# One table value per load in the block loops of two expert mixtures, without compares of the value

## The chip, the cores and the metric

The kernel runs on one core of one Trainium2 chip. The metric is the device time of one execution in microseconds (us), as the median of several runs. Beside it there is one execution with a profile, from which the rows below were read. Times inside the profile count from the start of its span.

## The reference, cut to what matters

A decoder of six parts works on `x` of 128 sequences of 64 tokens with 128 features, 8192 tokens in all, each part adding its result to `x`: attention, cross attention, a mixture of experts, a linear attention, a masked attention, a second mixture of experts.

```python
x = x + _L0_ffn_ref(_layernorm(x), ...)   # 8 experts, 2 per token, hidden 256, gelu, biases
...
x = x + _L1_ffn_ref(_layernorm(x), ...)   # 16 experts, 4 per token, hidden 176, silu(gate) * up, a shared expert
```

Each token is sent to the 2 (4) experts that a router picks for it. An expert multiplies the token by its first weight, applies the activation, multiplies by its second weight; the results are weighted and summed per token. In the first mixture an expert takes no more than a given number of tokens; further ones count with weight zero.

## The kernel before, in words

Both mixtures are built by one function, `routed_experts`. While the routing is worked out, every pair of token and expert is written as a row into a table in device memory (`rows_dram`, `moe_slots` in the profile), each expert in its own region. The rows are then processed in blocks of 128 that belong to one expert: 136 blocks in the first mixture (8192 x 2 / 128 + 8), 272 in the second (8192 x 4 / 128 + 16). How many blocks an expert has depends on the data, so `tables_dve` computes three small integer tables of one value per block: `weights_at` (the column at which the block's expert weights begin), `bias_at` (the same for the biases, first mixture alone) and `row_at` (the block's first row). The engines read these values into registers and use them as addresses.

The loop over blocks is written out in full on every engine; the order on each engine is that of the program, and semaphores join the engines. On TensorE the step u does, in this order: the turn of block u (L1713, a transpose of the loaded rows), the turn of the activations of block u-3 (L1727), the second matmul of block u-4 (L1735), the first matmul of block u-1 (L1719). In the same step ScalarE copies the turned block u (L1743), applies the activation of block u-1 (L1748 gelu, or L1761 silu) and, in the first mixture, weighs the result of block u-4 (L1803); in the second it copies and weighs in one instruction at the head of the step (L1797). VectorE copies the turned activations of block u-3 (L1775), takes the target numbers and, in the first mixture, adds the bias to the result of block u-4 (L1785, L1790), then adds the bias to block u-1 (L1754), or multiplies by the silu (L1768).

SyncE (SP) issues the transfer of each block into one of eight buffers `XS` (L1707). It waits before it until the transfer four blocks earlier has landed, and until the block eight earlier has given up its buffer: its target taken and its result weighed (first mixture) or copied (second). GpSimd (POOL) writes each block's result to device memory with an indirect transfer (L1812), at most four in flight. `block_loaded`, `x_copied`, `h_ready`, `hT_copied`, `y_copied`, `weighed` and `target_ready` are the semaphores between these.

Before the change each of TensorE, VectorE (first mixture) and SP reads four values of its table at every fourth block with `read_at` (L1697): one load instruction (TENSOR_LOAD) for the four, and for each value one register instruction that compares it with its bounds (FUSED_REGOPS) and one assertion (SEQ_ASSERT). On TensorE this stands at the start of every fourth step, on VectorE at the end, on SP ahead of the block's waits. A few register instructions that turn a value into an address (L1707, L1719, L1735, L1754, L1790) are there for every block besides. In the profile an engine's own queue, in which such instructions run, has a q behind its name: PEldq, DVEq, SPq.

Of the kernel before, what the change touches and what calls it, by code (L numbers as in the profile page):

```python
# [20 lines left out]
def after(eng, sem, count):  # L21

    if isinstance(count, int) and count <= 0:
        return
    eng.wait_ge(sem, count)
# [1149 lines left out]
def routed_experts(st, tag, w, experts, picks, hidden, gated, scales_count, batches, capacity=None, out_dram=None,  # L1175
                   route_mem=None, own_mem=None):

    nc, sem = st.nc, lambda name: st.sem(f"{tag}_{name}")
    s = Engines()
    E, K = experts, picks  # L1180
# [5 lines left out]
    SPARE = E * REGION  # L1186
# [7 lines left out]
    STRIDE = w.stride  # L1194
# [8 lines left out]
    def sb(name, shape, dt=FP32):  # L1203
        return mem.enter_context(nc.sbuf_tensor(f"{tag}_{name}", shape, dt))
# [14 lines left out]
    count, blocks, blocks_i = sb("count", [128, E]), sb("blocks", [128, E]), sb("blocks_i", [128, E], INT32)  # L1219
# [5 lines left out]
    weights_at, row_at = sb("weights_at", [1, NB], INT32), sb("row_at", [1, NB], INT32)  # L1225
# [82 lines left out]
    def batch_pe(pe, g):  # L1308
        for x in range(batches[g][1] // 4):
            c = batches[g][0] // 4 + x  # L1310
            turn_rows_pe(pe, g, x, XT_BANK + c % 2, c - 1)
        if gated:
            after(pe, exp_done, g)
        else:
            after(pe, picked, LINKS * (g - 1) + 1)
        logits_pe(pe, g, LOGIT_BANK)

    def rank_pe(pe, g, bank):
        pe.wait_ge(picked, LINKS * g + PICKS_MADE)
        n = batches[g][1]  # L1320
        out = PS[:, bank, 0:n * E]
        pe.matmul(out, st.before_r[:, :].bitcast(R), flat(chosen)[:, 0:n * E].bitcast(R), start=True, stop=False)
        for d in range(1, n):
            pe.matmul(out[:, E * d:n * E], st.ones_r[:, :].bitcast(R), flat(chosen)[:, 0:E * (n - d)].bitcast(R),
                      start=False, stop=False)
        pe.matmul(out.rearrange("p (t e) -> p t e", e=E), st.ones_r[:, :].bitcast(R),
                  before_batch[:, :].unsqueeze(1).to_broadcast([128, n, E]).bitcast(R), start=False, stop=True)\
          .then_inc(ranked, 1)
# [41 lines left out]
    def count_pe(pe):  # L1370
        pe.wait_ge(picked, LINKS * BATCHES)
        pe.matmul(PS[:, RANK_BANK, 0:E], st.ones[:, :], before_batch[:, :], start=True, stop=True).then_inc(counted, 1)
# [185 lines left out]
    if beside:  # L1558
# [5 lines left out]
        for g, (first, n) in enumerate(batches):  # L1564
            u = starts[g] + AT_SCATTER
# [123 lines left out]
    def exists(b):  # L1689
        return 0 <= b < NB  # L1690

    AT_ONCE = 4

    def read_at(at, engine, table, b, last):

        if b % AT_ONCE == 0 and exists(b):
            values = nc.values_load_multi_w_load_instructions(table[0:1, b:b + AT_ONCE], engines=[engine],  # L1697
                                                              min_val=0, max_val=last)[1]
            at.update(zip(range(b, b + AT_ONCE), values))

    def load_sp(sp, b, at):
        i, x = divmod(b, BODY)
        c = x % FLIGHT
        after(sp, block_loaded[c], 16 * (2 * i + x // FLIGHT))
        after(sp, target_ready, b - XS_RING + 1)
        after(sp, y_copied if gated else weighed, b - XS_RING + 1)
        sp.dma_start(XS[:, x % XS_RING, :], rows_dram[bass.ds(at, 128), :]).then_inc(block_loaded[c], 16)  # L1707

    def turn_x_pe(pe, b):
        i, x = divmod(b, BODY)  # L1710
        pe.wait_ge(block_loaded[x % FLIGHT], 16 * (2 * i + x // FLIGHT + 1))
        after(pe, x_copied, b - 1)
        pe.transpose(PS[:, XT_BANK + x % 2, 0:128], XS[:, x % XS_RING, 0:DIM], st.ident[:, :]).then_inc(x_turned, 1)  # L1713

    def gate_up_pe(pe, b, at):
        x = b % BODY
        after(pe, x_copied, b + 1)
        after(pe, h_ready if gated else h_summed, b - 1)
        pe.matmul(PS[:, GU_BANK + x % 2, 0:WIDTH], xT[:, x % 2, :], expert_w[:, bass.ds(at, WIDTH)],  # L1719
                  start=True, stop=True).then_inc(gu_ready, 1)  # L1720

    def turn_h_pe(pe, b):
        i, x = divmod(b, BODY)
        after(pe, h_ready, b + 1)
        after(pe, hT_copied, b - 1)
        for first in PIECES:
            mm = pe.transpose(PS[:, HT_BANK + x % 2, first:first + 128], H[:, x % H_RING, first:first + 128], st.ident[:, :])  # L1727
        mm.then_inc(h_turned, 1)
# [126 lines left out]
    def pe(eng, start=None, start_count=0):  # L1855
        eng.wait_ge(start, start_count)
        if not beside:
            batch_pe(eng, 0)
            for g in range(BATCHES):
                rank_pe(eng, g, RANK_BANK)  # L1860
                if g + 1 < BATCHES:
                    batch_pe(eng, g + 1)
                if gated:
                    shared_pe(eng, g)
        count_pe(eng)
        eng.wait_ge(tables, TABLES)
        eng.wait_ge(w_loaded, 16 * len(w.parts))

        at = {}
        for u in range(NB + DOWN):  # L1870
            read_at(at, mybir.EngineType.PE, weights_at, u, (E - 1) * STRIDE)
            if exists(u):
                turn_x_pe(eng, u)
            if exists(u - TURN_H):
                turn_h_pe(eng, u - TURN_H)
            if exists(u - DOWN):
                down_pe(eng, u - DOWN, at.pop(u - DOWN))
            if exists(u - GU):
                gate_up_pe(eng, u - GU, at[u - GU])

    def act(eng):
        if not beside:
# [28 lines left out]
    def dve(eng):  # L1911
        if not beside:
            start_dve(eng)
            for g in range(BATCHES):
                for _ in batch_dve(eng, g, (LOGIT_BANK, RANK_BANK)):
                    pass
                if gated:
                    shared_dve(eng, g)
        tables_dve(eng)
        if not gated:  # L1920
            eng.wait_ge(bias_loaded, 32)
        at = {}
        for u in range(NB + DOWN):
            if exists(u - TURN_H):
                hT_dve(eng, u - TURN_H)
            if exists(u - DOWN):
                target_dve(eng, u - DOWN)
                if not gated:
                    y_dve(eng, u - DOWN, at.pop(u - DOWN))
            if exists(u - GU):  # L1930
                if gated:
                    gated_dve(eng, u - GU)
                else:
                    bias_dve(eng, u - GU, at[u - GU])
            if not gated:
                read_at(at, mybir.EngineType.DVE, bias_at, u, (E - 1) * 384)
        for m in range(GROUPS):
            combine_dve(eng, m)
        if out_dram is None:
            eng.wait_ge(stats_done, TILES)  # L1940
# [30 lines left out]
    def sp(eng, start, start_count, bias_drams=()):  # L1971
        eng.wait_ge(start, start_count)
        by_expert = expert_w[:, :].rearrange("p (e f) -> p e f", e=E)
        if hidden < PADDED:
            eng.wait_ge(inner_zeroed, 2)
        for rows_at, cols, src in w.parts:
            eng.dma_start(by_expert[rows_at, :, cols], src).then_inc(w_loaded, 16)
        for src, part in zip(bias_drams, (slice(0, hidden), slice(hidden, hidden + DIM))):
            eng.dma_start(bias[:, :, part], src.partition_broadcast(128)).then_inc(bias_loaded, 16)
        pads_sp(eng)  # L1980
        eng.wait_ge(padded, 16 * (E + 1))
        for c in range(ROWS_RING):
            eng.wait_ge(scattered[c], 16 * K * sum(n for _, n in batches[c::ROWS_RING]))
        eng.wait_ge(tables, TABLES)

        at = {}
        for b in range(NB):
            read_at(at, mybir.EngineType.SP, row_at, b, SPARE + (E - 1) * 128)
            load_sp(eng, b, at.pop(b))
        for c in range(FLIGHT):  # L1990
            eng.wait_ge(block_stored[c], 16 * NB // FLIGHT)
        for m in range(GROUPS):
            result_sp(eng, m)
            if out_dram is not None and m >= YL_RING:
                store_sp(eng, m - YL_RING)
        if out_dram is not None:
            for m in range(GROUPS - YL_RING, GROUPS):
                store_sp(eng, m)
            eng.wait_ge(stored, 16 * GROUPS)
# [522 lines left out]
```

## Time and profile before

| | us |
|---|---|
| median of 3 runs | 3443.82 |
| lowest, highest | 3439.39, 3446.66 |
| the profiled execution | 3444.95 |
| its span, first to last instruction | 3443.2 |
| TensorE busy (matmuls) | 2879.4 |
| VectorE busy | 2349.3 |
| ScalarE busy | 1831.0 |
| GpSimd busy | 1603.7 |

The busy times are sums over all six parts, and the share of an engine says little about one part. The two block loops lie from 1512 to 1748 us and from 2950 to 3376 us of the span. In the rows, "x136" is a count; a timeline row has start, length, engine, line and operation, and in brackets the idle time before it with the instruction that seems to have ended it.

### The profile page before, as it was taken

Reading aid. Unit: us, or ns where it says so; the run is one execution under the profiler, and the core shown is the slowest. Engines: PE = TensorE matmul, PEld = TensorE weight load, DVE = VectorE, ACT = ScalarE, POOL = GpSimd, SP = SyncE. Lnnn points to the kernel's source line nnn. Section 1 sums busy time; section 2 is a strip of 40 time slices with the busy share of each in tenths; the row PEclk is TensorE's granted clock in tenths of the full one; section 3 lists DMA queues with packets and bytes.
Section 4 is the critical chain, followed back from the end, with each engine's and each line's share of the span. In section 5 each row is a group of like instructions: output and inputs, shape, how many; then the busy total and the mean of one; then the engine's idle time right before and its main releaser. Section 6 shows DMA issues by size and latency. Waiting matters only on the chain.

```text
span 3443.2 us, 86048 instructions
## 1 busy us (share of the span) xinstructions
PE 2879.4 (84%) x27299; PEld 2272.9 (66%) x27299; DVE 2349.3 (68%) x6546; ACT 1831.0 (53%) x5347; POOL 1603.7 (47%) x1907
## 2 busy tenths in 40 slices
PE   4999979999999999947739998999965565699992
PEld 3666669999999999936626666666653333576671
DVE  6787756877777777756675665889875555544446
ACT  3555568778778778724524443455543231355551
POOL 2222143454554554345523332666636766566662
PEclk8999989999999999979968998899977777899996
DMA  7000000000000000032240000000011111333337
GB/s 205 14 12 12 7 10 6 6 16 15 14 14 13 15 14 11 15 104 76 76 127 2 0 0 11 22 22 24 18 56 49 48 47 51 90 86 86 87 85 266
DMA packets 183678, 157.81 MB, mean 46 GB/s; under 512 B 40944, under 2 KB 159168, under 8 KB 183232
## 3 DMA queue, kind: packets, MB, share of 16 engines
q1 hardware_dynamic: 158016, 101.54, 10.8%
q0 software_dynamic: 25344, 52.35, 4.7%
q8 instruction: 160, 2.62, 0.3%
q14 instruction: 158, 1.29, 0.1%
HBM read 89.79 MB, written 64.01 MB: 45 GB/s over the span
## 4 chain that ended last, share of the span: by engine, by line
PE 68%; DVE 16%; issue 7%; DMA 2%; ACT 2%; POOL 2%; DVEq 2%; SPq 1%; ACTq 0%; POOLq 0%
PE PS L636 6%; PE PS L605 6%; PE PS L1719 6%; PE PS L1735 5%; PE PS L614 3%; PE PS L203 3%; PE PS L227 3%; PE PS L213 2%; PE PS L941 2%; PE PS L1727 2%; PE PS L178 2%; PE PS L593 2%; PE PS L971 2%; PE PS L1713 2%; PE PS L955 2%
## 5 line engine op out<-in xcount | busy, mean ns | idle before, releaser
L1812 POOL DMA_INDIRECT moe_results<-moe_Y,moe_target x408 | 393.4, 964 | 303.1 <-ACT moe_Y L1803 120.3
L1515 POOL DMA_INDIRECT moe_slots<-moe_rows,moe_where x384 | 380.1, 990 | 189.5 <-issue 110.2
L689 ACT ACTIVATE cross_E<-PS,cross_neg_top 128x128 f32<-128x128 f32 x1024 | 362.0, 373 | 30.2 <-DVE cross_neg_top L749 29.8
L743 DVE TENSOR_REDUCE cross_top<-PS 128x4 f32<-128x512 f32 x256 | 176.8, 691 | 191.7 <-PE PS L605 190.0
L1719 PE MATMUL PS<-moe_expert_w,moe_xT 128*128 x816 | 290.8, 439 | 0.0
L295 ACT ACTIVATE l_E<-l_E 128x512 f32<-128x512 f32 x256 | 161.5, 631 | 233.7 <-DVE l_E L358 232.0
L1735 PE MATMUL PS<-moe_expert_w,moe_HT 128*128 x1632 | 260.8, 282 | 26.2 <-DVE moe_HT L1775 26.1
L636 PE MATMUL PS<-cross_B,cross_CT 128*128 128x128 f32 x2048 | 271.6, 276 | 12.1 <-DVE X L771 12.1
L636 PEld LDWEIGHTS PS<-cross_B,cross_CT 128*128 128x128 f32 x2048 | 260.4, 191 | 28.6 <-issue 13.6
L605 PE MATMUL PS<-cross_KVT,cross_QA 128*128 128x128 f32 x2048 | 271.6, 276 | 3.9 <-ACT cross_E L689 3.2
L454 POOL TENSOR_TENSOR l_K_own<-l_K,own 128x512 f32<-128x512 f32 x128 | 132.2, 1039 | 265.8 <-ACT l_K L285 184.6
L605 PEld LDWEIGHTS PS<-cross_KVT,cross_QA 128*128 128x128 f32 x2048 | 250.4, 193 | 4.6 <-ACT cross_E L689 3.4
L1735 PEld LDWEIGHTS PS<-moe_expert_w,moe_HT 128*128 128x128 f32 x1632 | 214.0, 191 | 40.4 <-issue 34.3
L1775 DVE COPY moe_HT<-PS 128x256 f32<-128x256 f32 x408 | 170.7, 418 | 93.4 <-PE PS L1727 93.3
L681 ACT ACTIVATE cross_PT_high<-PS 128x512 fp32r<-128x512 f32 x256 | 154.2, 602 | 146.3 <-PE PS L614 145.3
L1160 POOL TENSOR_TENSOR linear_Q_own<-linear_Q,own 128x128 f32<-128x128 f32 x256 | 110.0, 455 | 261.7 <-ACT linear_K L1040 163.7
L1768 DVE TENSOR_TENSOR moe_H<-PS,moe_G 128x176 f32<-128x176 f32 x272 | 93.0, 342 | 191.0 <-ACT moe_G L1761 191.0
L689 ACT ACTIVATION_READ_ACCUMULATOR cross_E<-PS,cross_neg_top 128x1 f32 x1024 | 217.7, 213 | 0.0
L291 ACT ACTIVATE l_PT<-PS 128x512 f32<-128x512 f32 x256 | 152.5, 596 | 120.9 <-PE PS L213 119.9
L1713 PE MATMUL PS<-ident,moe_XS 128*128 128x128 f32 x408 | 115.5, 283 | 115.7 <-ACT moe_xT L1743 62.0
L352 DVE TENSOR_REDUCE l_top<-PS 128x8 f32<-128x512 f32 x256 | 174.6, 682 | 54.7 <-PE PS L203 54.2
L470 POOL TENSOR_TENSOR l_E<-l_E,l_group 128x512 f32<-128x512 f32 x128 | 162.6, 1276 | 84.1 <-DVE l_total L365 84.1
(335 smaller groups left out, 7951.6 us busy)
## 6 DMA issues: line engine op xcount, KB each, us to landing
moe_XS<-moe_slots SPq DMA_DIRECT2D x408, 65.0 KB, 1.9
moe_expert_w<-moe_results SPq DMA_DIRECT2D x16, 1024.0 KB, 9.7
moe_expert_w<-moe_results SPq DMA_DIRECT2D x16, 512.0 KB, 4.8
moe_results<-moe_Y,moe_target POOLq DMA_INDIRECT x408, 2.2
moe_slots<-moe_rows,moe_where POOLq DMA_INDIRECT x384, 2.3
craw<-in_ctx SPq DMA_DIRECT2D x32, 128.0 KB, 2.7
cross_C<-in_ctx SPq DMA_DIRECT2D x64, 64.0 KB, 2.3
l_cn<-in_ctx SPq DMA_DIRECT2D x16, 256.0 KB, 2.8
```

The costliest lines, as they stand in the source:

```text
L352: dve.tensor_reduce(out=eight(top[:, k % 2, :]), in_=logits(k), axis=AX.X, op=ALU.max).then_inc(top_ready, 1)
L470: eng.tensor_tensor(out=Ev, in0=Ev, in1=group[:, par, j, :].unsqueeze(1).to_broadcast([128, 8, 64]), op=ALU.mult).then_inc(grouped, 1)
L605: mm = pe.matmul(PS[:, S_BANK + r, 128 * p:128 * p + 128], QA[:, sp % 2, b, h:h + 2, :].rearrange("p h q -> p (h q)"), KVT[:, sp % 2, b, : ...
L636: mm = pe.matmul(PS[:, OUT_BANK, 0:128], CT[:, n % 2, h, :], w.B[:, h, :], start=(h == 0), stop=(h == HEADS - 1))
L689: act.activation(E[:, u % E_RING, part], PS[:, S_BANK + u % 2, part], ACT.Exp, scale=SCALE, bias=neg_top[:, u % 2, p:p + 1], accum_out=tot ...
L743: dve.tensor_reduce(out=top[:, u % 2, :], in_=by_head(PS[:, S_BANK + u % 2, :]), axis=AX.X, op=ALU.max)\
L1515: pool.indirect_dma_start(out=rows_dram[:, :], out_offset=bass.IndirectOffsetOnAxis(ap=where[:, g % ROWS_RING, j, k:k + 1], axis=0), in_=r ...
L1713: pe.transpose(PS[:, XT_BANK + x % 2, 0:128], XS[:, x % XS_RING, 0:DIM], st.ident[:, :]).then_inc(x_turned, 1)
L1719: pe.matmul(PS[:, GU_BANK + x % 2, 0:WIDTH], xT[:, x % 2, :], expert_w[:, bass.ds(at, WIDTH)], start=True, stop=True).then_inc(gu_ready, 1)
L1735: mm = pe.matmul(PS[:, Y_BANK + x % 2, 0:DIM], HT[:, x % 2, first:first + 128], expert_w[:, bass.ds(at + (WIDTH + first), DIM)], start=(p ...
L1775: dve.tensor_copy(HT[:, x % 2, :], PS[:, HT_BANK + x % 2, 0:PADDED]).then_inc(hT_copied, 1)
L1812: pool.indirect_dma_start(out=y_dram[:, :], out_offset=bass.IndirectOffsetOnAxis(ap=target[:, x % Y_RING:x % Y_RING + 1], axis=0), in_=Y[: ...
```

## The change

Each value is read by a load of its own, with the compares left out (`skip_runtime_bounds_check_because`). On TensorE the load of block u's value is at the end of step u (the first is ahead of the loop), on VectorE at the end of step u as before, but in every step; on SP it stands behind the three waits of its block, directly before the transfer.

```diff
-    AT_ONCE = 4
-    def read_at(at, engine, table, b, last):
-        if b % AT_ONCE == 0 and exists(b):
-            values = nc.values_load_multi_w_load_instructions(table[0:1, b:b + AT_ONCE], engines=[engine],
-                                                              min_val=0, max_val=last)[1]
-            at.update(zip(range(b, b + AT_ONCE), values))
-    def load_sp(sp, b, at):
+    def load_sp(sp, b):
         i, x = divmod(b, BODY)
         c = x % FLIGHT
         after(sp, block_loaded[c], 16 * (2 * i + x // FLIGHT))
         after(sp, target_ready, b - XS_RING + 1)
         after(sp, y_copied if gated else weighed, b - XS_RING + 1)
+        at = nc.values_load(row_at[0:1, b:b + 1], engines=[mybir.EngineType.SP], min_val=0, max_val=SPARE + (E - 1) * 128,
+                            skip_runtime_bounds_check_because="a region's first row plus 128 times the block's number in it")
         sp.dma_start(XS[:, x % XS_RING, :], rows_dram[bass.ds(at, 128), :]).then_inc(block_loaded[c], 16)
+    def expert_at(engine, table, b, step):
+        return nc.values_load(table[0:1, b:b + 1], engines=[engine], min_val=0, max_val=(E - 1) * step,
+                              skip_runtime_bounds_check_because="a count of E - 1 comparisons, times the step")
 # TensorE
-        at = {}
+        at = {0: expert_at(mybir.EngineType.PE, weights_at, 0, STRIDE)}
         for u in range(NB + DOWN):
-            read_at(at, mybir.EngineType.PE, weights_at, u, (E - 1) * STRIDE)
             if exists(u):
                 turn_x_pe(eng, u)
...
             if exists(u - GU):
                 gate_up_pe(eng, u - GU, at[u - GU])
+            if u > 0 and exists(u):
+                at[u] = expert_at(mybir.EngineType.PE, weights_at, u, STRIDE)
 # VectorE, end of step u
-            if not gated:
-                read_at(at, mybir.EngineType.DVE, bias_at, u, (E - 1) * 384)
+            if exists(u) and not gated:
+                at[u] = expert_at(mybir.EngineType.DVE, bias_at, u, 384)
 # SP
-        at = {}
         for b in range(NB):
-            read_at(at, mybir.EngineType.SP, row_at, b, SPARE + (E - 1) * 128)
-            load_sp(eng, b, at.pop(b))
+            load_sp(eng, b)
```

## Rows read from the trace of the kernel before

**Rows 1.** Windows, both block loops: us, busy per engine, granted clock, DMA share, GB/s.
```profile
1512.00:1748.00 236.00, 181.66 (x1194) 147.36 (x1195) 149.25 (x528) 117.61 (x399) 123.49 (x129) 0.99 0.28 75
2950.00:3376.00 426.00, 391.55 (x2420) 297.55 (x2421) 209.33 (x804) 229.69 (x808) 257.44 (x266) 0.99 0.33 85
```

**Rows 2.** Source line L1713, first loop, then second: ns min/median/max, first and last start.
```profile
L1713 PE MATMUL PS<-ident,moe_XS x136: 272/273/477, 1511.4 to 1747.6; 128*128 128x128 f32 x136
...
L1713 PE MATMUL PS<-ident,moe_XS x272: 272/273/477, 2949.8 to 3375.6; 128*128 128x128 f32 x136
```

**Rows 3.** Waits of TensorE, first loop: us in total, times, longest.
```profile
PE PS L1713 <- ACT moe_xT L1743: 27.7, 32, 1.0
PE PS L1735 <- DVE moe_HT L1775: 26.1, 33, 1.1
```

**Rows 4.** Timeline of TensorE, some four blocks of the first loop.
```profile
1624.17 0.27 PE L1713 MATMUL PS<-ident,moe_XS 128*128 128x128 f32 x1
...
1625.37 0.27 PE L1713 MATMUL PS<-ident,moe_XS 128*128 128x128 f32 x1
...
1626.62 0.71 PE L1735 MATMUL PS<-moe_expert_w,moe_HT 128*128 x4 [0.76 <-DVE moe_HT L1775]
...
1627.60 0.27 PE L1713 MATMUL PS<-ident,moe_XS 128*128 128x128 f32 x1
...
1629.79 0.30 PE L1713 MATMUL PS<-ident,moe_XS 128*128 128x128 f32 x1 [0.82 <-ACT moe_xT L1743]
```

**Rows 5.** Timeline of TensorE, second loop.
```profile
3203.91 0.27 PE L1713 MATMUL PS<-ident,moe_XS 128*128 128x128 f32 x1
...
3205.28 0.27 PE L1713 MATMUL PS<-ident,moe_XS 128*128 128x128 f32 x1
...
3207.45 0.30 PE L1713 MATMUL PS<-ident,moe_XS 128*128 128x128 f32 x1 [0.64 <-ACT moe_xT L1743]
```

**Rows 6.** Source line L1697, one read on TensorE's queue, first loop.
```profile
L1697 PEldq FUSED_REGOPS  x4: 146/148/151, 1621.6 to 1622.4; - x4
...
L1697 PEldq TENSOR_LOAD <-moe_weights_at x1: 332/332/332, 1621.2 to 1621.2; - x1
```

**Rows 7.** Source line L25 (waits) behind that read, TensorE's queue.
```profile
L25 PEldq EVENT_SEMAPHORE  x5: 51/51/51, 1622.7 to 1623.6; - x5
```

**Rows 8.** Source line L1697, one read on TensorE's queue, second loop.
```profile
L1697 PEldq FUSED_REGOPS  x4: 146/148/151, 3206.2 to 3207.1; - x4
...
L1697 PEldq TENSOR_LOAD <-moe_weights_at x1: 333/333/333, 3205.6 to 3205.6; - x1
```

**Rows 9.** Source line L1697, one read on VectorE's queue, first loop.
```profile
L1697 DVEq FUSED_REGOPS  x4: 183/186/190, 1624.9 to 1625.7; - x4
...
L1697 DVEq TENSOR_LOAD <-moe_bias_at x1: 344/344/344, 1624.5 to 1624.5; - x1
```

**Rows 10.** Source line L1683, loads of one value on SP, ahead of the first loop.
```profile
L1683 SPq TENSOR_LOAD <-moe_pad_row x8: 267/276/493, 1492.8 to 1501.0; - x8
```

**Rows 11.** Source line L1697, SP's first read of the first loop.
```profile
L1697 SPq FUSED_REGOPS  x4: 147/150/152, 1508.3 to 1509.1; - x4
...
L1697 SPq TENSOR_LOAD <-moe_row_at x1: 322/322/322, 1507.9 to 1507.9; - x1
```

**Rows 12.** Timeline of VectorE at its read.
```profile
1624.46 0.42 DVE L1754 TENSOR_TENSOR moe_H<-PS,moe_bias 128x256 f32<-128x256 f32 x1
```

**Rows 13.** Timeline of ScalarE, first loop, then second: the instruction that frees a buffer.
```profile
1629.89 0.39 ACT L1803 ACTIVATE moe_Y<-moe_Y,moe_XS 128x128 f32<-128x128 f32 x1
...
3204.89 0.37 ACT L1797 ACTIVATE moe_Y<-PS,moe_XS 128x128 f32<-128x128 f32 x1 [0.46 <-PE PS L1735]
```

**Rows 14.** Source line L1707, the transfer behind the weighing of rows 13.
```profile
L1707 SPq DMA_DIRECT2D moe_XS<-moe_slots x1: 333/333/333, 1630.5 to 1630.5; - x1
```

**Rows 15.** DMA issues of the page: count, KB each, us to landing.
```profile
moe_XS<-moe_slots SPq DMA_DIRECT2D x408, 65.0 KB, 1.9
```

**Rows 16.** Timeline of GpSimd, first loop.
```profile
1629.35 0.96 POOL L1812 DMA_INDIRECT moe_results<-moe_Y,moe_target  x1 [0.30 <-ACT moe_Y L1803]
```

## The prediction

> **What bounds the kernel now.** The change touches only the block loops of the two mixtures, so I read first how long those loops last and who is busy in them. The windows view gives 236 us for the 136 blocks of the first mixture and 426 us for the 272 of the second, with TensorE busy for 182 and 392 us of them, more than any other engine, at a granted clock of 0.99, that is at the 2.4 GHz level almost throughout [rows 1]. No other stage overlaps these loops, so what they lose is lost from the end. The first and last turn of a block (L1713) give the pace: (1747.6 - 1511.4) / 135 = 1.750 us a block in the first, (3375.6 - 2949.8) / 271 = 1.571 in the second [rows 2].
>
> Then the waits and the timeline of TensorE. In the first mixture TensorE waits 32 and 33 times, for L1743 and for L1775, once each per four blocks [rows 3]. The timeline shows how: blocks follow each other at 1.20 us when nothing interferes (1624.17 to 1625.37), then come 0.76 before L1735 and 0.82 before L1713 [rows 4]. In the second mixture the undisturbed pace is 1.37, and there is one pause of 0.64 per four blocks [rows 5]. The undisturbed pace is that of the matmuls themselves: they follow without a gap.
>
> The named releasers had long been done. What happens in each pause is in the rows of L1697. On TensorE's queue a load starts at 1621.2, the four compares begin at 1621.6, and the next block's first wait comes at 1622.7: 1.1 us, 0.28 for each compare with its assertion, and 1.5 in all in which the queue issues nothing [rows 6, 7]. TensorE itself had matmuls in hand for the first part of it and stood still for the rest. The second mixture shows the same [rows 8]. VectorE has a read of its own in the first mixture only: load at 1624.5, compares from 1624.9 to 1625.7 [rows 9], and just behind it L1735 waits for L1775. So two read stalls per four blocks there, one in the second: this is the whole difference between pace and matmuls.
>
> **The change part by part.** *Compares removed.* Four times 0.28 = 1.1 us per four blocks go from TensorE's queue [rows 6], as much from VectorE's [rows 9] and about 1.0 from SP's.
>
> *Loads added on TensorE.* One load per block in place of one per four. A load of four values holds the queue for 0.4 us from its start to the next instruction [rows 6]; one case took 0.6 [rows 8]. For one value SP's loads of the padding rows are the nearest, 276 ns [rows 10], where a load of four of its took 322 [rows 11]: little is saved with fewer values, and I keep 0.4. It is in the same place as now, between the gate matmuls of one block and the turn of the next, and its value is used more than half a block later. Between the first wait of a block and that of the next the queue needs 0.9 us (five waits, 1622.7 to 1623.6, with three register instructions in between) [rows 7]. So 0.9 + 0.4 = 1.3 us of queue per block. In the second mixture that is under the matmuls' 1.37 and costs nothing, as long as the queue may run ahead of the matmuls; if that cover went, it would cost 0.4 a block. In the first it is 0.1 over the matmuls' 1.20 and becomes a bound: 1.30. Bounds for the load: nothing, and 0.6.
>
> The Trainium skill says otherwise in "DMA: Bandwidth & Descriptors", section "Latency and other measured facts": it gives a floor of some 600 ns for a tensor_load and says that the compiler unrolls four-fold to amortize it, which speaks against this change. By the rows 0.4 is usual; by that floor the queue would need 1.5 a block in both loops, which is the first rival's case.
>
> *Loads added on VectorE, first mixture.* A load starts with L1754's 0.42 us and lasts as long, 1624.5 to 1624.9 [rows 9, 12], so it lies beside that instruction. VectorE is busy 149.25 / 135 = 1.11 us a block [rows 1]. From below the load adds nothing, from above its whole 0.4, that is 1.51 a block; because of the overlap I take some 0.1 (what follows L1754 starts a little later): 1.2, under the bound of the others.
>
> *Loads on SP, and moved.* This is the new cost. SP now reads four rows before it waits, in idle time; afterwards each read stands behind the three waits of its block and in front of the block's transfer. Behind it in the queue are only the next blocks' transfers. The ring has eight buffers, so the transfer of block b waits until block b-8 is weighed (L1803), and that falls in the step in which block b-4 is turned. In the trace: turn at 1627.60 [rows 4], weighing from 1629.89 to 1630.28 [rows 13], transfer issued at 1630.5 [rows 14], landed 1.9 later [rows 15]. With an allowance of 0.05 until the turn can start, that is 2.68 + 0.22 + 1.9 + 0.05 = 4.85 over four blocks, 1.21 a block: hidden today. With 0.31 for the load (276 ns [rows 10] and an allowance of 0.03 to the next instruction) it is 5.16, or 1.29 a block. If the first block's matmuls are spread as they are after a pause, some 0.12 is added: 1.32. So the first mixture gets a second bound close to the first. In the second mixture the buffer is free when L1797 has copied the result, 3203.91 to 3205.26 [rows 5, 13]: 1.35 + 0.22 + 0.31 + 1.9 + 0.05 = 3.83, against four times 1.37 = 5.48. Hidden there, with 1.6 to spare.
>
> *GpSimd* has no edit, but must keep pace: a store of results takes 0.96 and 0.30 before the next [rows 16], 1.26 a block. No block of either loop can be faster than this in the long run.
>
> *The starts.* The first transfer of a mixture waits for SP's first read; there the compares from 1508.3 to 1509.1 fall away [rows 11], 1.0 us in each mixture. On the other hand the mean paces contain the filling of the pipeline, some 2 us that stay. I set these off against each other.
>
> *Sum.* First mixture: the bounds are 1.26 (GpSimd), 1.2 (VectorE), 1.29 to 1.32 (SP and the ring), 1.30 (queue of TensorE); I take 1.31. 135 x (1.750 - 1.31) = 59.4 us. Second mixture: 271 x (1.571 - 1.37) = 54.5 us. Together 113.9. The profiled execution took 3444.95 us, of which 3443.2 are its span; it lies 1.1 above the median of the runs shown. 3444.95 - 113.9 = 3331.
>
> **The rivals.** *The load costs more in the queue.* Each load holds TensorE's queue for 0.6, as in the one case at 3205.6 [rows 8]: 0.9 + 0.6 = 1.5 a block in both loops. 135 x 0.25 + 271 x 0.07 = 53 us saved: 3392. For it: that row. Against it: the group of rows 6 has 0.4. The Trainium skill's floor for a tensor_load, named above, would give the same.
>
> *The compares stay.* If the removed instructions return in another form, the queue needs 0.9 + 0.4 + 0.28 = 1.58 a block: 135 x 0.17 = 23 us saved in the first loop, 271 x 0.01 lost in the second: 3424. Against it: the 146 ns of these instructions [rows 6] are for two comparisons, and nothing else in the loop needs them.
>
> *Slower: no load is covered.* Now three blocks of four pass without a read. If the queue never gets ahead of TensorE again, each block pays its matmuls, the whole load and a restart. The restart is the first block after a pause, which takes about 0.1 longer; so 1.20 + 0.4 + 0.1 = 1.7 in the first loop, 1.37 + 0.4 + 0.1 = 1.87 in the second: 135 x 0.05 saved, 271 x 0.30 lost, 3519. It decides from 0.32 of uncovered time per block, where 135 x (0.55 - 0.32) saved in the first loop meet 271 x (0.32 - 0.20) lost in the second. For it: every read now leads to a pause. Against it: at 1621.2, when the load starts, TensorE has matmuls to run, and the queue's own 0.9 a block leaves it 0.47 of lead to win in each block of the second loop.
>
> **How the numbers follow.** The forecast, with both loops near their bounds, has 0.78; the costlier load 0.09; staying compares 0.03; uncovered loads 0.04; mixtures of these, a loop half way, 0.06. The forecast's own range: below, GpSimd's 1.26 in the first loop, 135 x 0.05 = 7 us less, 3324, and a few us for the spread of the runs shown (3439 to 3447) and the starts, so 3318. Above, VectorE's 1.51 in the first loop, 27 us more, 3358; I extend to 3370 for part of a load uncovered in the second loop (0.05 x 271 = 14). With half of the mixtures this holds about 8 in 10. A measurement of this kernel can tell about 0.2%, 7 us, from no change. Faster by more: the forecast, the two rivals that save 53 and 21 us, most mixtures, 0.94. Within: 0.02. Slower: 0.04.
>
> **What would show it.** In the changed kernel the rows of the compares (408 on TensorE's and SP's queues, 136 on VectorE's) should be gone and each loop should have one load per block. L1713's pace should be even: 1.37 in the second loop with no pause per four blocks, and near 1.31 in the first, with short waits of TensorE for the transfer of a block (moe_XS) or for its own queue. If the first loop waits for neither and runs at 1.26, GpSimd bounds it. If loads on TensorE's queue last 0.6 and the second loop runs at 1.5, the first rival holds. The forecast is wrong if pauses of 0.4 or more remain in the second loop, or if the first mixture shows a new wait of VectorE behind its own load.

## The result, and the profile after

| | before, us | after, us |
|---|---|---|
| median | 3445.24 of 4 runs | 3340.70 of 4 runs |
| lowest, highest | 3439.39, 3447.23 | 3333.01, 3342.41 |
| the profiled execution | 3444.95 | 3333.01 |
| its span | 3443.2 | 3331.2 |

The ratio of the times is 0.9695, with an interval from 0.9675 to 0.9715: 104.5 us less by the medians. The profiled execution of the changed kernel is the fastest of its four.

The same source line as in [rows 2] is L1706 now. Its two rows, first loop and then second, give the paces:

```profile
L1706 PE MATMUL PS<-ident,moe_XS x136: 272/273/475, 1510.7 to 1705.8; 128*128 128x128 f32 x136
...
L1706 PE MATMUL PS<-ident,moe_XS x272: 272/273/476, 2891.7 to 3263.3; 128*128 128x128 f32 x136
```

First loop: 195.1 us in place of 236.2, that is 1.445 a block, where 1.31 was forecast. Second loop: 371.6 in place of 425.8, 1.371 a block, where 1.37 was forecast. Saved are 41.1 and 54.2 us, 95.3 together.

The windows view shows that TensorE hardly idles in the second loop any more, 376 of 385 us busy against 392 of 426 in [rows 1]; in the first it is busy for 164 of 178:

```profile
1512.00:1690.00 178.00, 163.60 (x1090) 132.80 (x1090) 141.29 (x482) 108.19 (x365) 112.30 (x118) 0.99 0.34 91
2885.00:3270.00 385.00, 376.11 (x2448) 302.40 (x2448) 202.99 (x822) 232.40 (x816) 262.75 (x271) 0.99 0.36 96
```

The reads of the first loop by source line: L1709 is the read of TensorE and VectorE, L1698 that of SP. The rows of a line's answer list all that the line issues, and there are loads alone, one for each block; the compares of [rows 6, 9, 11] are gone.

```profile
L1709 PEldq TENSOR_LOAD <-moe_weights_at x133: 296/303/459, 1511.8 to 1704.0; - x133
L1709 DVEq TENSOR_LOAD <-moe_bias_at x133: 297/305/483, 1513.2 to 1704.8; - x133
...
L1698 SPq TENSOR_LOAD <-moe_row_at x132: 262/267/435, 1511.8 to 1702.6; - x132
```

The timeline of TensorE in the second loop, the turns alone: 1.37, 1.36 and 1.37 apart with no idle time before them. The pause that came once in four blocks in [rows 5] is gone.

```profile
3101.05 0.27 PE L1706 MATMUL PS<-ident,moe_XS 128*128 128x128 f32 x1
...
3102.42 0.27 PE L1706 MATMUL PS<-ident,moe_XS 128*128 128x128 f32 x1
...
3103.78 0.27 PE L1706 MATMUL PS<-ident,moe_XS 128*128 128x128 f32 x1
...
3105.15 0.27 PE L1706 MATMUL PS<-ident,moe_XS 128*128 128x128 f32 x1
```

In the first loop TensorE has a new wait. Its waits in most of that loop (line, releaser, us in total, times, longest) are one row, where [rows 3] had two with other releasers. SP's own queue waits for the weighing (L1800) of the block whose buffer it needs, as it did before (112.6 us in 125 waits):

```profile
PE PS L1706 <- DMA moe_XS<-moe_slots: 14.1, 16, 1.3
```

```profile
SPq L25 <- ACT moe_Y L1800: 70.2, 115, 3.4
```

So the first loop runs against the transfers, as forecast, but the forecast spoke of short waits, and 16 are of up to 1.3 us. The chain of work in order of time (start, length, what) shows one of them:

```profile
1598.76 0.33 PE PS L1706
...
1599.86 0.16 DVE moe_target L1782
1600.02 0.03 issue
1600.06 0.27 SPq L1698
1600.33 0.04 issue
1600.37 0.04 SPq L1700
1600.40 0.04 issue
1600.44 0.03 SPq L1700
1600.47 0.04 issue
1600.51 2.97 DMA moe_XS<-moe_slots
1603.48 0.04 issue
1603.53 0.33 PE PS L1706
```

It is the round named in the prediction: a buffer comes free, SP's load of 0.27 stands between that and the issue, then the transfer, then the turn. What is not as forecast is the 2.97 of the transfer, where [rows 15] have a median of 1.9.

**What the profiled total hides.** The spans differ by 112.0 us, the loops by 95.3. Of the rest 13.9 lie in the stage between the last turn of the first loop and the start of the masked attention. Its windows, first of before, then of after, show the same counts of instructions, but a granted clock of 0.86 and of 0.90; TensorE is busy 13.9 us less:

```profile
1747.60:2153.10 405.50, 328.83 (x5424) 230.12 (x5422) 249.60 (x686) 156.11 (x293) 118.05 (x265) 0.86 0.09 25
```

```profile
1705.80:2097.40 391.60, 314.91 (x5424) 222.09 (x5423) 250.20 (x686) 156.08 (x293) 117.66 (x265) 0.90 0.09 26
```

The change touches nothing there but the end of the last blocks. A granted clock between the two levels means that part of the time runs at 1.2 GHz and part at 2.4. In the profiles of the ten other kernels below, with the same code there, this stage takes 397 to 410 us at 0.85 to 0.88, so the 391.6 at 0.90 belongs to this one execution. It made the profiled execution meet the forecast better than the loops did. By the medians 104.5 us were saved, 9 more than the 95.3 of the loops; no run shows where these lie. The paces of the loops are therefore the better measure, and the table of experiments gives them.

### The profile page after: what moved, and what is told of

The parts are those of the page before. It is cut to its first block, busy times and chain, and to the rows that moved or that the text cites. A ratio compares the mean times of both kernels' runs of the same rounds, so it can differ in the third digit from the quotient of the medians.

```text
span 3331.2 us, 84858 instructions
## 1 busy us (share of the span) xinstructions
PE 2841.3 (85%) x27299; PEld 2263.7 (68%) x27299; DVE 2341.2 (70%) x6546; ACT 1831.1 (55%) x5347; POOL 1607.3 (48%) x1907
## 4 chain that ended last, share of the span: by engine, by line
PE 68%; DVE 16%; issue 6%; DMA 4%; ACT 2%; POOL 2%; SPq 1%; DVEq 1%; ACTq 0%; POOLq 0%
PE PS L636 6%; PE PS L605 6%; PE PS L1716 6%; PE PS L1732 5%; PE PS L614 3%; PE PS L203 3%; PE PS L227 3%; PE PS L213 2%; PE PS L1724 2%; PE PS L178 2%; PE PS L941 2%; DMA moe_XS<-moe_slots 2%; PE PS L593 2%; PE PS L971 2%; PE PS L595 2%
## 5 line engine op out<-in xcount | busy, mean ns | idle before, releaser
L818 POOL CAST cross_lat_high<-cross_KVT 128x256 fp32r<-128x256 f32 x32 | 13.0, 405 | 391.5 <-ACT cross_KVT L672 391.5
L759 DVE TENSOR_TENSOR cross_E<-cross_E,cross_share 128x512 f32<-128x512 f32 x256 | 190.1, 743 | 8.9
```

Of the source, the lines that this page charges most:

```text
L759: dve.tensor_tensor(out=Ev, in0=Ev, in1=share[:, u % 2, :].unsqueeze(2).to_broadcast([128, 4, 128]), op=ALU.mult).then_inc(probs_ready, 1)
```

## The experiments

Times are medians in us, ratios are against the kernel before on the same chip in the same job, paces are us a block from the first and the last turn.

| kernel | time | ratio and interval | first loop | second loop |
|---|---|---|---|---|
| before | 3445.2 | 1 | 1.750 | 1.571 |
| after | 3340.7 | 0.9695 (0.9675 to 0.9715) | 1.445 | 1.371 |
| four values per load, no compares | 3332.1 | 0.9679 (0.9661 to 0.9697) | 1.373 | 1.368 |
| one value per load, with compares | 3404.4 | 0.9885 (0.9849 to 0.9921) | 1.586 | 1.521 |
| after, TensorE reads as before | 3407.1 | 0.9888 (0.9858 to 0.9917) | 1.549 | 1.578 |
| after, VectorE reads as before | 3348.0 | 0.9728 (0.9696 to 0.9760) | 1.519 | 1.371 |
| after, SP's load ahead of its waits | 3328.9 | 0.9672 (0.9648 to 0.9697) | 1.373 | 1.367 |
| after, 9 buffers | 3320.7 | 0.9628 (0.9592 to 0.9665) | 1.260 | 1.370 |
| after, 12 buffers | 3311.2 | 0.9619 (0.9599 to 0.9638) | 1.259 | 1.370 |
| four values, no compares, 12 buffers | 3318.8 | 0.9632 (0.9609 to 0.9654) | 1.244 | 1.369 |
| 12 buffers, second load on TensorE, used | 3430.3 | 0.9958 (0.9941 to 0.9976) | 1.632 | 1.597 |
| 12 buffers, second load on TensorE, unused | 3316.2 | 0.9625 (0.9596 to 0.9654) | 1.260 | 1.365 |

The theory was the prediction's: compares and loads are time in an engine's queue, and the first loop goes by SP, the transfers and the ring of buffers. The rivals were that the loads themselves cost something else, and that TensorE's queue or VectorE sets the first loop's new pace.

### The two halves of the change apart

Before's reads, with the compares left out:

```diff
             values = nc.values_load_multi_w_load_instructions(table[0:1, b:b + AT_ONCE], engines=[engine],
-                                                              min_val=0, max_val=last)[1]
+                                                              min_val=0, max_val=last,
+                                                              skip_runtime_bounds_check_because="...")[1]
```

> The kernel before with its compares left out and nothing else changed: still four values per load. If the compares were the whole cost and the number of loads matters little, the second loop runs at 1.37 us a block as in the changed kernel. Ring theory (the first loop of the changed kernel waits for block transfers, whose start the load on SP delays): here SP reads ahead of its waits again, so the first loop should fall from the changed kernel's 1.445 by about 0.31 / 4 = 0.08 to some 1.37, and the run should be about 10 us faster than the changed kernel. Queue theory (the first loop is held by TensorE's queue, 0.9 + 0.4 a block): the queue needs about 1.0 a block here, the first loop goes to GpSimd's 1.26, 25 us faster than the changed kernel.

And the changed kernel with the compares put back:

```diff
     def expert_at(engine, table, b, step):
-        return nc.values_load(table[0:1, b:b + 1], engines=[engine], min_val=0, max_val=(E - 1) * step,
-                              skip_runtime_bounds_check_because="...")
+        return nc.values_load(table[0:1, b:b + 1], engines=[engine], min_val=0, max_val=(E - 1) * step)
```

and the same in SP's load.

> The changed kernel with the compares kept: one value per load and one compare with its assertion behind each. If the queue's time per block decides, TensorE's queue needs 0.86 + 0.36 + 0.28 = 1.5 in both loops: the second loop goes from 1.37 to 1.50, 35 us, the first from 1.445 to about 1.52, 10 us: some 45 us slower than the changed kernel and still 60 faster than before. If spreading the reads over the blocks is what brought the gain and a read is hidden with or without its compare, it is as fast as the changed kernel within 10 us.

Without the compares and with four values per load the loops end sooner still than in the changed kernel (source line L1714, both loops):

```profile
L1714 PE MATMUL PS<-ident,moe_XS x136: 272/273/477, 1510.9 to 1696.2; 128*128 128x128 f32 x136
...
L1714 PE MATMUL PS<-ident,moe_XS x272: 272/273/477, 2891.6 to 3262.3; 128*128 128x128 f32 x136
```

185.3 us in the first loop, against 195.1 after the change; 370.7 in the second, against 371.6. So leaving out the compares is enough for the whole gain, and on top of it one value at a time gives nothing: in the first loop the changed kernel is 9.8 us behind, because of where SP's load stands (below). (The totals, 3332.1 and 3340.7, agree with that, but their intervals overlap.)

With the compares kept, each block has one of them on TensorE's queue (source line L1708, three blocks of the second loop), and the turns are 1.48 and 1.49 apart:

```profile
L1708 PEldq TENSOR_LOAD <-moe_weights_at x3: 298/302/307, 3099.8 to 3102.8; - x3
L1708 PEldq FUSED_REGOPS  x2: 151/151/151, 3100.2 to 3101.6; - x2
L1708 PEldq SEQ_ASSERT  x2: 18/18/18, 3100.4 to 3101.9; - x2
```

```profile
3100.56 0.28 PE L1705 MATMUL PS<-ident,moe_XS 128*128 128x128 f32 x1
...
3102.04 0.30 PE L1705 MATMUL PS<-ident,moe_XS 128*128 128x128 f32 x1
...
3103.53 0.30 PE L1705 MATMUL PS<-ident,moe_XS 128*128 128x128 f32 x1
```

This kernel still beats the one before, by 38 us in the medians of its job. Where the compares stay, reading one value at a time does help, with one compare in each block in place of four in every fourth: 1.521 for 1.571 in the second loop and 1.586 for 1.750 in the first. The two halves of the change overlap, and only without compares has the second nothing left to give.

The 1.49 is more than the 1.37 of the matmuls: the queue is the bound. In the changed kernel a load takes 0.36 from its start to the next instruction (the median over the loop in the trace). With 0.28 for the compare and its assertion, 1.49 leaves 0.85 for all else in the queue, where the prediction had 0.9. The first loop came out slower than expected, 1.586 for 1.52. A likely reason is that SP's compare stands behind the waits too: from the end of a weighing to the issue it takes 0.88 there (median), 0.54 after the change. No run tests this alone.

### What a load costs on TensorE's queue

The changed kernel with 12 buffers (below) and two loads a block on TensorE, one for the first matmul and one for the second:

```diff
                 at[u] = expert_at(mybir.EngineType.PE, weights_at, u, STRIDE)
+                again[u] = expert_at(mybir.EngineType.PE, weights_at, u, STRIDE)
...
-                down_pe(eng, u - DOWN, at.pop(u - DOWN))
+                down_pe(eng, u - DOWN, again.pop(u - DOWN))
```

> Twelve buffers, and on TensorE's queue two loads per block whose values are both used, one by the first matmul, one by the second (in the run before, the load whose value nothing used is not in the trace). Queue theory: 0.86 + 2 x 0.36 = 1.58 a block in both loops, against 1.26 and 1.37 with one load: 43 and 57 us, so some 100 us slower than the twelve-buffer run. If a load does not hold the queue for its length, both loops stay.

Second loop, the loads and the turns by source line:

```profile
L1709 PEldq TENSOR_LOAD <-moe_weights_at x544: 296/302/454, 2925.3 to 3362.9; - x182
...
L1706 PE MATMUL PS<-ident,moe_XS x272: 272/301/476, 2928.9 to 3361.6; 128*128 128x128 f32 x136
```

544 loads for 272 blocks, 1.597 a block, and 1.632 in the first loop: 119 us more than with one load and 12 buffers. The median step of the second loop is 1.587, and 0.85 from above with twice 0.36 makes 1.57; the first loop's 1.632 is 0.06 over that, for which no row is shown. By the paces the loops account for 50 and 62 us of the 119. One load, then, makes 1.21 of queue a block by this sum, below both loops' pace, and a second one, or a compare and its assertion, puts the queue above the matmuls' 1.37. The rival in which each load costs 0.6 is out: two such loads would give 0.85 + 1.2 = 2.05.

An earlier form of this experiment, also with 12 buffers, had the second load without a use of its value:

```diff
+                expert_at(mybir.EngineType.PE, weights_at, u, STRIDE)
                 at[u] = expert_at(mybir.EngineType.PE, weights_at, u, STRIDE)
```

> Twelve buffers as in the run with that ring, and on TensorE's queue every block's value loaded twice, the second one used. Queue theory of the prediction (0.86 us a block and some 0.36 to 0.4 for each load, one after the other, the matmuls beside them): 0.86 + 2 x 0.36 = 1.58 a block in both loops, so the first loop goes from 1.26 to 1.58 and the second from 1.37 to 1.58, some 100 us slower than the twelve-buffer run, about 3410. If the queue does not stand still for the length of a load, both loops stay where they were.

It took 3316.2 us, about as long as the kernel with 12 buffers alone. Its second loop has one load a block:

```profile
L1709 PEldq TENSOR_LOAD <-moe_weights_at x272: 295/302/445, 2875.6 to 3248.3; - x136
```

The unused load is not in the trace, so this says nothing of its cost.

### One engine's read at a time

TensorE's read put back as it was, everything else as after the change:

```diff
-        at = {0: expert_at(mybir.EngineType.PE, weights_at, 0, STRIDE)}
+        at = {}
         for u in range(NB + DOWN):
+            read_at(at, mybir.EngineType.PE, weights_at, u, (E - 1) * STRIDE)
...
-            if u > 0 and exists(u):
-                at[u] = expert_at(mybir.EngineType.PE, weights_at, u, STRIDE)
```

> The changed kernel with TensorE's read as it was: four values per load with four compares. By the rows of before the second loop has this one pause alone, so it should be back at 1.57 us a block, 54 us. In the first loop each pause of about 0.8 per four blocks lies in the ring's round as well, so it should rise from 1.445 to 1.55 to 1.6. Together 70 to 75 us slower than the changed kernel. If SP's read, not TensorE's, had made the pauses of the second loop, it stays at 1.37.

And VectorE's:

```diff
-            if exists(u) and not gated:
-                at[u] = expert_at(mybir.EngineType.DVE, bias_at, u, 384)
+            if not gated:
+                read_at(at, mybir.EngineType.DVE, bias_at, u, (E - 1) * 384)
```

> The changed kernel with VectorE's read as it was. The second loop has no such read and stays at 1.37. In the first loop the pause of 0.76 per four blocks comes back: 1.445 to about 1.55 to 1.65, 15 to 27 us slower than the changed kernel. If VectorE's pause was only a consequence of TensorE's, the first loop stays at 1.445.

With TensorE's old read the second loop is back at 1.578, before's pace, so its 54 us come from TensorE's queue alone:

```profile
L1715 PE MATMUL PS<-ident,moe_XS x272: 272/273/476, 2916.4 to 3344.0; 128*128 128x128 f32 x136
```

In the first loop TensorE's old read costs 14 us and VectorE's old read 10 us (1.549 and 1.519, less 1.445, times 135). With VectorE's, TensorE waits again for VectorE's copy (L1781), as for L1775 in [rows 3]:

```profile
PE PS L1741 <- DVE moe_HT L1781: 11.7, 24, 0.8
PE PS L1715 <- DMA moe_XS<-moe_slots: 5.8, 9, 1.1
```

VectorE's part costs less than was expected (10 us for 15 to 27), and the two together, 24 us, are less than the 41 which the change saved in this loop. A reason can be seen in the rows, though no run tests it: when one stall is back, waits for transfers remain but are fewer (5.8 us here, 14.1 after the change), so the costs overlap and don't add up. SP's old read alone was not put back. It stood ahead of the waits, and SP waited for 112.6 us in this loop before, so its compares had room.

### SP's load, and the buffers

SP's load moved ahead of the three waits of its block:

```diff
     def load_sp(sp, b):
         i, x = divmod(b, BODY)
         c = x % FLIGHT
+        at = nc.values_load(row_at[0:1, b:b + 1], engines=[mybir.EngineType.SP], ...)
         after(sp, block_loaded[c], 16 * (2 * i + x // FLIGHT))
         after(sp, target_ready, b - XS_RING + 1)
         after(sp, y_copied if gated else weighed, b - XS_RING + 1)
-        at = nc.values_load(row_at[0:1, b:b + 1], engines=[mybir.EngineType.SP], ...)
```

> The changed kernel with SP's load moved ahead of the three waits of its block. Ring theory: the transfer starts 0.31 us earlier behind the weighing, over four blocks, so the first loop's 1.445 falls by 0.08, 10 us in all; the second loop stays at 1.37. Queue theory: no change in either loop.

The load behind the waits, with a longer ring; `x % XS_RING` becomes `b % XS_RING` at the five places that use `XS`, and the other kernel has 9 for 12:

```diff
-    XS_RING, Y_RING, YL_RING, H_RING, FLIGHT, BODY, NTH = 8, 8, 4, 4, 4, 8, 34
+    XS_RING, Y_RING, YL_RING, H_RING, FLIGHT, BODY, NTH = 12, 8, 4, 4, 4, 8, 34
```

> The changed kernel with twelve buffers for loaded blocks in place of eight. Ring theory: each transfer can start four blocks earlier, late ones are covered, and the first loop goes from 1.445 to the next bound, 1.26 (GpSimd) to 1.30 (TensorE's queue): 20 to 25 us faster than the changed kernel; the second loop stays at 1.37. Queue theory: the first loop stays near 1.445 and the time is that of the changed kernel.

> The changed kernel with nine buffers, one more. Ring theory: the round of 5.25 us (measured in the changed kernel: 2.8 from a turn to the weighing, 0.54 to the transfer, 1.9 until it has landed) is spread over five blocks, 1.05 each, and bounds nothing; only the transfers that land some 1.5 us late, once in about ten blocks, still stop TensorE for 5.25 + 1.5 - 5 x 1.26 = 0.4 or so: 1.26 to 1.30 in the first loop, 20 us faster than the changed kernel. If the first loop were held by something that the number of buffers only shifts, it falls by an eighth of its excess over 1.21, to 1.41.

The load moved ahead: the time from the end of a weighing to the issue of the transfer for its buffer, 0.54 after the change, falls to 0.24 (medians over the blocks), and the first loop ends at 1.373 a block, as with four values per load, which also has its reads ahead of the waits. That is 9.7 us for 0.30 on SP.

```profile
L1706 PE MATMUL PS<-ident,moe_XS x136: 272/273/478, 1509.5 to 1694.9; 128*128 128x128 f32 x136
```

One buffer more takes away 25 us of the first loop, more than the load does, and three further ones add nothing there. First the turns and TensorE's waits of the kernel with 9 buffers, then the turns of that with 12:

```profile
L1706 PE MATMUL PS<-ident,moe_XS x136: 272/273/477, 1510.6 to 1680.8; 128*128 128x128 f32 x136
```

```profile
PE PS L1706 <- DMA moe_XS<-moe_slots: 0.6, 1, 0.6
```

```profile
L1706 PE MATMUL PS<-ident,moe_XS x136: 272/273/475, 1510.4 to 1680.4; 128*128 128x128 f32 x136
```

16 waits for transfers have become one. GpSimd is now the engine without a pause: its timeline with 9 buffers shows a store every 1.26 us and only its 0.30 between two of them:

```profile
1604.31 0.95 POOL L1809 DMA_INDIRECT moe_results<-moe_Y,moe_target  x1 [0.30 <-ACT moe_Y L1800]
1605.57 0.96 POOL L1809 DMA_INDIRECT moe_results<-moe_Y,moe_target  x1 [0.30 <-ACT moe_Y L1800]
1606.83 0.96 POOL L1809 DMA_INDIRECT moe_results<-moe_Y,moe_target  x1 [0.31 <-DMA moe_results<-moe_Y,moe_target]
```

The kernels with 9 and 12 buffers beat both kernels of this study. To tell GpSimd from TensorE's queue, the 12 buffers were also given to the kernel with four values per load:

> Four values per load without compares, and twelve buffers. If GpSimd's stores bound the first loop of the twelve-buffer run (1.26), it stays at 1.26 here, and the time is that of the twelve-buffer run within 0.3%. If TensorE's queue with its load per block bounds it (0.86 + 0.36 = 1.22 at best, with the waits in it 1.26), the first loop falls to the matmuls' 1.21, 7 us faster.

```profile
L1714 PE MATMUL PS<-ident,moe_XS x136: 272/273/477, 1509.5 to 1677.4; 128*128 128x128 f32 x136
```

It has the same time as one value per load with 12 buffers, within what the intervals tell (3318.8 and 3311.2). Once the ring has slack, the number of values per load makes no difference to the time.

The first loop's pace lies between the two that were expected, 1.244. Of its 135 steps 82 take 1.20 to 1.215, the pace of the matmuls, and GpSimd falls behind: a store starts 0.9 us after its weighing at the 10th block and 4.6 at the 127th. So GpSimd does not hold the turns there. With 9 and 12 buffers and a load in each block the turns keep to 1.26, but from 1530 to 1675 us no wait of TensorE, VectorE or ScalarE for a store is in those traces either. Whether TensorE's queue holds them stays open. What GpSimd bounds is the end of the stage: in all three kernels its 136 stores, one every 1.26 us, begin the last at 1689.6 to 1691.0, and the reading of the results, which waits for all of them, starts 2.3 to 2.4 us later.

## Why the prediction was right, and where not

**Total.** Forecast 3331; the median is 3340.7, inside the range, and the profiled execution 3333.0. The mechanism held, but the second loop carries it: the first loop's gain was forecast 18 us too high, and that the total came so near is in part luck, the 9 us (in the profiled execution 16.7) that were saved outside the loops.

**The reading of before.** Two sentences of it do not hold. The two pauses of [rows 4], 0.76 and 0.82, are 1.58 us per four blocks, where pace and matmuls differ by 4 x 0.55 = 2.2; in the second loop 0.64 stands against 0.8. They are most of the difference, and the rest is matmuls that are spread behind a pause (from 1622.83 to the turn at 1624.17 it is 1.34 us, where 1.20 is the pace). And of the named releasers one had not long been done: L1775 ran from 1626.06 to 1626.48, 0.14 before L1735 started. It was itself late, behind VectorE's read, as the prediction says further on.

```profile
1626.06 0.42 DVE L1775 COPY moe_HT<-PS 128x256 f32<-128x256 f32 x1 [1.17 <-PE PS L1727]
```

**Compares.** Right. They held the queues, and the second loop's gain, 54.2 us against 54.5 in the sum, is theirs alone: it is there with four values per load, and gone with TensorE's old read.

**The load on TensorE's queue.** Right, and the cover as well: 0.36 was measured and 0.85 follows from it, where 0.4 and 0.9 were taken. The kernel with two used loads shows that it would be a bound, had it been larger. The Trainium skill's floor of some 600 ns for a tensor_load ("DMA: Bandwidth & Descriptors", section "Latency and other measured facts") doesn't agree with this trace: 303 ns for one value, 332 for four [rows 6].

**The load on VectorE.** Its upper bound, 1.51 a block, is out: with 9 or 12 buffers VectorE does the same loads at 1.26.

**GpSimd as the lowest bound.** Right for the stage, whose end waits for the last store. Not for the turns: the 1.244 in the table undercuts it, as TensorE may run ahead while GpSimd falls behind. In 136 blocks the backlog did not reach it.

**The first loop's 1.31.** This is the step that was mis-sized, 41.1 us saved in place of 59.4. The bound was named rightly (SP's load and the ring; TensorE waits for moe_XS, and a load moved or a buffer more speeds it up), and the usual step fits: its median, from one turn's weight load to the next, is 1.29. The failing term is "landed 1.9 later" [rows 15], taken for each transfer although it is a median. In this loop some transfers land late, 2.97 us after their issue in the one shown, and a ring whose round is the bound has no slack for them. Of the 135 steps 15 took over 1.9 us; 14 of them, listed in the last section, are together 17.0 us longer than 14 median steps. 135 x 1.29 + 17.0 = 191.2, and the remaining 4 us to 195.1 are not traced. The median of a transfer's time was the wrong row for a bound by a ring. The spread could be read before the change, in the view of L1707:

```profile
DMA to landing us min/median/max: 1.8/1.9/3.2
```

**The starts.** Small, as was assumed: the first loop starts at 1510.7 in place of 1511.4, 0.7 of the 1.0 us set off. The second loop's start can't be told from the clock of the stage ahead of it.

**The rivals.** None came: no compares remain, no load is uncovered, none costs 0.6.

## What to carry to other kernels

A comparison of a loaded value with its bounds is not free where an engine's queue runs close to its matmuls: with its assertion each took 0.28 us here, four in a row emptied TensorE, and leaving them out was enough for the whole gain. Spreading the reads over the blocks helped only while the compares were there. A load of a register that needs no wait belongs ahead of the waits, not between the wait and the transfer that it feeds. Before a ring of buffers becomes a loop's bound, compare its round with the slowest transfers and not with the median: one more buffer, nine for eight, was worth 25 us of the loop and 20 of the time.

## What was not expected of the hardware

The late transfers come at even distances, and at each of them the DMA engines also carry a packet of the program itself. The DMA view of four microseconds around the late transfer shown above has, besides the queues of the transfers and the stores, this row (packets, MB, share):

```profile
q8 instruction: 1, 0.02, 1.7%
```

It is one packet of 16,384 bytes that starts at 1601.37 and occupies its DMA engine for 1.07 us; the transfer that was issued at 1600.51 landed at 1603.48. All such packets of queue q8 in the first loop of the changed kernel, with the end and the length of the next long step of TensorE (worked out from the trace's records, in us; a turn counts from its weight load here):

```
packet at   1513.93 1530.42 1545.29 1557.73 1572.20 1586.77 1601.37
next turn   1517.39 1532.66 1547.40 1560.24 1574.41 1589.41 1603.52
step           2.18    2.52    2.73    2.57    2.41    2.58    2.26

packet at   1615.32 1629.66 1644.32 1659.44 1673.40 1686.15 1700.73
next turn   1617.88 1632.21 1646.78 1661.57 1675.94 1688.91 1703.19
step           2.56    2.71    2.66    2.54    2.49    2.52    2.32
```

14 packets, 14 steps of 2.18 us or more; only one other step is over 1.9. The packets occupy an engine for 0.9 to 1.5 us each. In the second loop they come every 9.85 blocks, and the trace has 26 instructions a block on TensorE and its queue, so one comes every 256 instructions. With the compare and its assertion, 28 a block, they come every 9.16 blocks, again 256; with four values per load and no compares, 25.25 a block, every 10.11, or 255. So they are very likely TensorE's own instructions, and a kernel with more instructions there has more of them. With 9 buffers there are again 14 such packets, and only the first of them precedes a step over 1.9 us: a transfer is issued some 2.8 us before its turn there (median), in place of 2.05, and the delay is covered.

The Trainium skill ("Runtime: NRT & Kernel Launch", section "Instruction fetch mechanics") has the blocks of 16 KiB and 256 instructions, and calls the cost of crossing into the next one mostly hidden. The size and the distance agree with this trace; the cost was hidden in the kernel before, where TensorE waits for no transfer in this loop, and with more buffers, but the steps behind the packets cost 17 us in the changed kernel.

That the packet delays the transfer by sharing a DMA engine with it is the likely mechanism, and the packets of the transfers bear it out. Of the 144 packets of the one issued at 1600.51, 135 start between 1601.4 and 1602.05. The last nine, a sixteenth, start one after another from 1602.44 on, just where the fetch packet ends (1601.37 + 1.07). At nine of the 14 fetch packets no packet of a row transfer starts for 0.26 us or more before the end, and then the next one starts within 0.02 us of it. It is still read from times alone: no run takes the fetch away, and the records don't say which DMA engine a packet used.
